# Four buffers in place of two for gathered rows and index columns in the layer loops of a graph network

## What was changed

`xg` and `idx` get four buffers (`DEPTH = 4`). VectorE copies the index columns four windows ahead, GpSimd's wait for a free row buffer refers to the window four back, and the loops over full windows on GpSimd, TensorE and VectorE have bodies of four windows; those of ScalarE and of the transfer queue still have two. The other buffers stay at two. To make room, the tiles used before the layers (`src_i`, `src_n`, `wgt_n`, `lo_t`, `hi_t`) share the memory of `segmax`, `den` and `num`, and the gathers of segment sums signal through the row buffers' semaphores.

```diff
+        DEPTH = 4
-            xg = [sb(f"xg{i}", [P, K, 2, D], F32, c) for i in range(2)]
+            xg = [sb(f"xg{i}", [P, K, 2, D], F32, c) for i in range(DEPTH)]
-            idx = [sb(f"idx{i}", [P, 2, K], I32, c) for i in range(2)]
-            idx_full = sb("idx_full", [P, FULLW + 2, 2, K], I32, c)
+            idx = [sb(f"idx{i}", [P, 2, K], I32, c) for i in range(DEPTH)]
+            idx_full = sb("idx_full", [P, FULLW + DEPTH, 2, K], I32, c)
...
-            src_i = sb("src_i", [ROWS, W], I32, c)
-            src_n = sb("src_n", [ROWS, W], F32, c)
+            src_i = segmax[0:ROWS, :].bitcast(I32)
+            src_n = den[0][0:ROWS, :]
...
-            Z0, ... = 2 * NG, ...
+            Z0, ... = DEPTH * NG, ...
+            dn_in = [xg_in[n // NG][n % NG] for n in range(MC)]
...
                         for k in range(NG * gt):
                             if k % gt == 0:
-                                g_.wait_ge(z_ps, NG * g + k // gt + 1 - NG * 2 + Z0)
+                                g_.wait_ge(z_ps, NG * g + k // gt + 1 - NG * DEPTH + Z0)
...
-                        with g_.Fori(0, FULL_PAIRS) as i:
-                            for b in range(2):
-                                window(l * LW + 2 * i + b, 2 * i + b, l, b)
+                        with g_.Fori(0, FULLW // DEPTH) as i:
+                            for b in range(DEPTH):
+                                window(l * LW + DEPTH * i + b, DEPTH * i + b, l, b)
...
-                        forward(g0, 0, l, 0)
-                        with pe.Fori(0, FULL_PAIRS - 1) as i:
-                            forward(g0 + 2 * i + 1, i, l, 1)
-                            back(g0 + 2 * i, 0)
-                            forward(g0 + 2 * i + 2, i + 1, l, 0)
-                            back(g0 + 2 * i + 1, 1)
+                        forward(g0, 0, l, 0, 0, 0)
+                        with pe.Fori(0, FULLW // DEPTH - 1) as i:
+                            for n in range(1, DEPTH + 1):
+                                forward(g0 + DEPTH * i + n, DEPTH // 2 * i + n // 2, l, n % 2, i + n // DEPTH, n % DEPTH)
+                                back(g0 + DEPTH * i + n - 1, (n - 1) % 2)
...
-                    def window(g, w, i, l, b, width=W):
+                    def window(g, w, i, l, b, place, width=W):
                         link = Chain(v, dve_step, g * STEPS)
                         v.wait_ge(l_ok, g + 1 + L0)
                         if width == W:
-                            next_lists(w + 2, b)
+                            next_lists(w + DEPTH, place)
```

More of the change, by code:

```diff
@@ L502, in gnn @@
             zT = sb("zT", [D2, MT * P], F32, c)
-            src_i = sb("src_i", [ROWS, W], I32, c)
-            src_n = sb("src_n", [ROWS, W], F32, c)
-            wgt_n = sb("wgt_n", [ROWS, W], F32, c)
+            src_i = segmax[0:ROWS, :].bitcast(I32)
+            src_n = den[0][0:ROWS, :]
+            wgt_n = den[1][0:ROWS, :]
             src_t = xin.rearrange("p t d -> p (t d)")[0:ROWS, 0:W]
-            lo_t = sb("lo_t", [ROWS, W], F32, c)
-            hi_t = sb("hi_t", [ROWS, W], F32, c)
+            lo_t = num[0][0:ROWS, :]
+            hi_t = num[1][0:ROWS, :]
             off_t = x_acc.rearrange("p t d -> p (t d)")[0:ROWS, 0:W]
@@ L512, in gnn @@
                 sem(n) for n in ("pads_ok", "in_lists", "list_step", "lists_ok", "out_lists", "fx_in", "lin_ok"))
-            xg_in = [[sem(f"xg_in{i}_{gr}") for gr in range(NG)] for i in range(2)]
+            xg_in = [[sem(f"xg_in{i}_{gr}") for gr in range(NG)] for i in range(DEPTH)]
             ea_in, rp_in, st_out = (
@@ L522, in gnn @@
                 sem(n) for n in ("carry_ok", "prow_ps", "pold_in", "pdiff_ok", "pexp_ok", "pnew_ok", "patched"))
-            dn_in = [sem(f"dn_in{i}") for i in range(MC)]
             hin_ok, hinT_ps, hinT_sb, y_ps, ysum_ok, yroot_ok, y_ok, yT_ps, zT_sb, o_ps = (
@@ L533, in gnn, with xg_count, dn_count @@
             LAST_LISTS = sum(E - h * HALF - FULLW * W - s * W // 2 > 0 for s in range(LAST) for h in range(2))
-            Z0, U0, L0, M0, S0, BP0, BS0, A0, D0 = 2 * NG, NG, 2, 2, 2, 2 * BU, BU + 1, 2, 1
+            Z0, U0, L0, M0, S0, BP0, BS0, A0, D0 = DEPTH * NG, NG, 2, 2, 2, 2 * BU, BU + 1, 2, 1
             PAIRS = LW // 2
             FULL_PAIRS = FULLW // 2
[L539 to L543, removed]
+            XG_LAYER = 32 * GT * FULLW // DEPTH + 32 * GT // 2 * LAST // DEPTH
+            dn_in = [xg_in[n // NG][n % NG] for n in range(MC)]
+            def xg_count(l, turn_, gt, n):
+                before = 32 * GT * turn_ if gt == GT else 32 * GT * FULLW // DEPTH
+                return l * (XG_LAYER + (16 * MT if n < MC else 0)) + before + 32 * gt
+            def dn_count(l):
+                return (l + 1) * (XG_LAYER + 16 * MT)
             def ea_count(l, i):
@@ L643, in _ @@
                     sp.sem_inc(tab_out, 16)
-                    load_lists(0, 0, 2)
+                    load_lists(0, 0, DEPTH)
                     load(0, 0, 0, True)
@@ L647, in _ @@
                     sp.wait_ge(pads_ok, 3)
-                    load_lists(2, 2, FULLW)
-                    load_lists(FULLW, 0, 2)
+                    load_lists(DEPTH, DEPTH, FULLW)
+                    load_lists(FULLW, 0, DEPTH)
                     load_small_lists()
@@ L730, in _ @@
                         g_.wait_ge(idx_last_in, 16 * LAST_LISTS)
-                        with g_.Fori(0, FULL_PAIRS) as i:
-                            for b in range(2):
-                                window(l * LW + 2 * i + b, 2 * i + b, l, b)
+                        with g_.Fori(0, FULLW // DEPTH) as i:
+                            for b in range(DEPTH):
+                                window(l * LW + DEPTH * i + b, DEPTH * i + b, l, b)
                         for s in range(LAST):
-                            window(l * LW + FULLW + s, None, l, s % 2, GT // 2, s)
+                            window(l * LW + FULLW + s, None, l, s, GT // 2, s)
                         for b in range(2):
@@ L747, in _, with forward @@
                     pe.sem_inc(back_ps, BP0)
-                    def forward(g, i, l, b, gt=GT):
+                    def forward(g, i, l, b, turn_, place, gt=GT):
                         pe.wait_ge(ea_in[b], ea_count(l, i))
@@ L766, in forward @@
                                       start=True, stop=True)
-                            pe.wait_ge(xg_in[b][gr], xg_count(l, i, gt))
+                            pe.wait_ge(xg_in[place][gr], xg_count(l, turn_, gt, NG * place + gr))
                             for j in range(gt):
                                 ins = pe.matmul(ps[gr][:, j * P:(j + 1) * P],
-                                                xg[b][:, gr * gt + j, :, :].rearrange("p h d -> p (h d)"), ident[:, :],
+                                                xg[place][:, gr * gt + j, :, :].rearrange("p h d -> p (h d)"), ident[:, :],
                                                 start=False, stop=True, skip_group_check=True)
@@ L789, in layer @@
                         g0 = l * LW
-                        forward(g0, 0, l, 0)
-                        with pe.Fori(0, FULL_PAIRS - 1) as i:
-                            forward(g0 + 2 * i + 1, i, l, 1)
-                            back(g0 + 2 * i, 0)
-                            forward(g0 + 2 * i + 2, i + 1, l, 0)
-                            back(g0 + 2 * i + 1, 1)
-                        forward(g0 + FULLW - 1, FULL_PAIRS - 1, l, 1)
-                        back(g0 + FULLW - 2, 0)
+                        forward(g0, 0, l, 0, 0, 0)
[3 more added lines that the diff above has]
+                                back(g0 + DEPTH * i + n - 1, (n - 1) % 2)
+                        for n in range(FULLW - DEPTH + 1, FULLW):
+                            forward(g0 + n, n // 2, l, n % 2, n // DEPTH, n % DEPTH)
+                            back(g0 + n - 1, (n - 1) % 2)
                         for s in range(LAST):
-                            forward(g0 + FULLW + s, FULL_PAIRS + s // 2, l, s % 2, GT // 2)
+                            forward(g0 + FULLW + s, FULL_PAIRS + s // 2, l, s % 2, None, s, GT // 2)
                             back(g0 + FULLW + s - 1, (s - 1) % 2, GT // 2 if s else GT)
@@ L1068, in _ @@
                         v.tensor_scalar(tcur[:, 1:2], tcur[:, 0:1], EPS, None, ALU.mult).then_inc(tcur_ok, 1)
-                        with v.Fori(0, FULL_PAIRS) as i:
-                            for b in range(2):
-                                window(l * LW + 2 * i + b, 2 * i + b, i, l, b)
+                        with v.Fori(0, FULLW // DEPTH) as i:
+                            for n in range(DEPTH):
+                                window(l * LW + DEPTH * i + n, DEPTH * i + n, DEPTH // 2 * i + n // 2, l, n % 2, n)
                         for s in range(LAST):
-                            window(l * LW + FULLW + s, FULLW + s, FULL_PAIRS + s // 2, l, s % 2, W // 2)
```

(3 more changed lines are left out.)

## The program it belongs to

```python
def _genconv(x, src, dst, ea, W1, b1, lg, lb, W2, b2, t):
    m = relu(x[src] + ea) + EPS
    logits = m * t
    mx = segment_max(logits, dst, num_segments=N)
    e = exp(logits - mx[dst])
    denom = segment_sum(e, dst, num_segments=N)
    alpha = e / denom[dst]
    agg = segment_sum(m * alpha, dst, num_segments=N)
    h = (agg + x) @ W1 + b1
    h = relu(_ln(h, lg, lb))
    return h @ W2 + b2

x = x @ encW + encb
ea = edge_attr @ eencW + eencb
x = _genconv(x, src, dst, ea, ..., t[0])
for i in range(1, 4):
    h = relu(_ln(x, normG[i], normB[i]))
    x = x + _genconv(h, src, dst, ea, ..., t[i])
x = relu(_ln(x, normG[0], normB[0])) @ linW + linb
# outside: added to the input, then a second, single pass that scatters
# h[dst] * edge_weight to src and is added too
```

## The kernel as it stood

| | us |
|---|---|
| median of 3 runs | 11310.62 |
| lowest, highest | 11303.45, 11312.82 |
| the profiled execution | 11303.96 |
| its span in the profile | 11302.2 |

### Its profile

One profiled execution on the slowest core, in us unless ns is written; L12 is line 12 of the kernel. 1 busy time (PEld: TensorE's weight loads), 2 busy tenths in 40 slices (PEclk: granted clock), 3 DMA queues, 4 the chain that ended last, 5 costly groups with the idle time before them and its releaser, 6 DMA issues. The chain is left out here.

```text
span 11302.2 us, 87122 instructions
## 1 busy us (share of the span) xinstructions
PE 5127.6 (45%) x22750; PEld 3578.4 (32%) x22750; DVE 5961.9 (53%) x8070; ACT 3008.5 (27%) x4424; POOL 6792.6 (60%) x6468
## 2 busy tenths in 40 slices
PE   2444344443333333333333334233333358888887
PEld 1333233332222222222222223222222245555554
DVE  4434344353444444444444545444445458888887
ACT  1222232232232323232332323233223331111110
POOL 4555555544656565555565654665656538888887
PEclk7666666666566566666666656566666669999998
DMA  4333333332333333323333332233333335555554
GB/s 123 109 97 109 99 98 109 97 114 64 97 99 99 95 103 94 103 67 95 94 104 94 104 94 83 79 103 93 104 94 104 92 96 97 91 96 97 92 97 83
DMA packets 780496, 1091.37 MB, mean 97 GB/s; under 512 B 501053, under 2 KB 543663, under 8 KB 778659
## 3 DMA queue, kind: packets, MB, share of 16 engines
q1 hardware_dynamic: 453902, 862.82, 22.4%
q0 software_dynamic: 322624, 224.55, 14.4%
q10 hardware_dynamic: 3916, 3.40, 0.1%
HBM read 610.39 MB, written 479.85 MB: 96 GB/s over the span
## 5 line engine op out<-in xcount | busy, mean ns | idle before, releaser
L723 POOL DMA_INDIRECT xg<-h_tab,idx x4992 | 4767.6, 955 | 3634.7 <-issue 2701.9
L972 DVE COPY idx<-idx_full 128x24 int32 x208 | 37.4, 180 | 4156.4 <-ACT zl L879 4153.0
L784 PE MATMUL turn<-ident,den 128*128 128x128 f32 x2592 | 489.7, 333 | 3345.4 <-ACT st_all L887 3268.7
L1277 POOL DMA_INDIRECT acc<-vm,tgt x1026 | 1596.1, 1556 | 378.3 <-issue 297.9
L875 ACT ACTIVATE u<-zl,attrB 128x512 f32<-128x512 f32 (+1 forms) x672 | 748.4, 1121 | 3421.8 <-remote 2965.3
L784 PEld LDWEIGHTS turn<-ident,den 128*128 128x128 f32 x2592 | 392.8, 220 | 3392.8 <-ACT st_all L887 3312.2
L769 PEld LDWEIGHTS zl<-ident,xg 128*128 128x128 f32 x5184 | 981.5, 257 | 1088.5 <-issue 962.7
L769 PE MATMUL zl<-ident,xg 128*128 128x128 f32 x5184 | 987.5, 339 | 571.5 <-issue 471.6
L765 PE MATMUL zl<-ea,attrW 128*128 128x512 f32 (+1 forms) x1008 | 756.2, 844 | 804.6 <-DVE rx L985 738.7
L887 ACT ACTIVATE st_all<-turn 128x512 f32<-128x512 f32 (+1 forms) x1344 | 745.3, 577 | 410.2 <-PE turn L784 325.7
L1526 DVE TENSOR_TENSOR spreadz<-turn,hi_hot 128x2560 f32<-128x2560 f32 x270 | 762.5, 2824 | 65.4 <-ACT gh L1411 26.6
(11 more groups left out here) (258 smaller groups left out, 7285.8 us busy)
## 6 DMA issues: line engine op xcount, KB each, us to landing
sums<-st_all SPq DMA_DIRECT2D x208, 1536.0 KB
ea<-feat SPq DMA_DIRECT2D x158, 768.0 KB
srcB<-src_flat SPq DMA_DIRECT2D x108, 768.0 KB
rp<-run_pen SPq DMA_DIRECT2D x210, 384.2 KB
xg<-h_tab,idx POOLq DMA_INDIRECT x4992
run_head<-zeros SPq DMA_DIRECT2D x216, 192.0 KB
hd<-run_head SPq DMA_DIRECT2D x108, 384.0 KB
ea<-in_edge_attr_dram SPq DMA_DIRECT2D x104, 384.0 KB
```

The lines of the kernel that those rows point to most:

```text
L723: g_.indirect_dma_start(xg[b][:, k, h, :], None, h_tab[:, :], bass.IndirectOffsetOnAxis(ap=idx[b][:, h, k:k + 1] if small is None else idx ...
L784: ins = pe.transpose(ps[6 + (b + r) % 2][:, j * P:(j + 1) * P], sum_v[:, gr * gt + j, :], ident[:, :])
L1277: g_.indirect_dma_start(acc[i][:, :], bass.IndirectOffsetOnAxis(ap=tgt[b][:, t_:t_ + 1], axis=0), vm[b][:, t_, :], None, compute_op=ALU.ad ...
```

## Forecast, written ahead of the run

The prediction took gather issue on GpSimd, 30.2 us per full window, as the new limit: 11311 us less 7.8 x 200 = 1560 us gives 9750 us, plus some 70 us for late rows, so 9820 us, between 9650 and 11000.

## Measured

The kernel now needs 0.95% more time.

The changed kernel takes 11417.83 us (11408.03 to 11426.7), the kernel before, in the same comparison, 11309.78 us (11303.45 to 11316.52). The ratio is 1.0095, with a 95% interval from 1.0082 to 1.0108. The predicted 9820 us and the whole range were missed, and the sign with them.

What follows compares the result with a forecast made beforehand.

Steps and rivals of the forecast that it cites:

- Neither the copy nor a free buffer holds the gather back: GpSimd in full windows: columns copied four windows ahead, a row buffer for each, so gathers no longer wait; about 1560 us saved.
- the 8 us that GpSimd waits in each window: Layer loops: after 24 gathers GpSimd idles about 8 us in a closed loop, until VectorE's index copy releases the next gather.
- 7.8 us off nearly every full window: Full windows fall from 38.0 to 30.2 us; about 200 of 208 count, 1560 us in all.
- The limit of 30.2 us per window: Full windows: issue of 24 gathers, 1.26 us apart, becomes the limit, 30.2 us in place of 38.0 us.
- slack: TensorE has a window's last zl matmuls 15 us after the first gather, so it was called not full.
- what did not fit: Weak step: ScalarE waits until 4 us after the current batch; if something else holds it, little is gained.
- The gain that the prediction sought: Whole kernel: 11311 us down to 9820 us, from gathers no longer held back; chance of faster 0.80.
- The way to a slower time: Four-window loop bodies stall at jumps back, 8 us in each of 52 passes, nothing gained: 11730 us; chance of slower 0.12.

## Review

### Why the prediction was wrong

**The main cause.** The changed kernel is 0.95% slower because four row buffers let GpSimd issue the gathers of six windows in one unbroken run at the start of each layer (five in the first), where the kernel before issued those of three, and in such a run TensorE gets on slowly and its signals reach ScalarE late. With the longer code and all buffers kept, but gathers held to the order of before, the kernel took 11349.08 us against 11340.88 us, a ratio of 1.0011. So of the 0.95% about 0.84 come from the order of the gathers, and 0.11 from the code and everything else (two comparisons, each with about 0.1 of uncertainty). In the traces the first two windows of a layer grow from about 101 us to 167 us, 265 us over four layers, and the last windows, whose rows are already there, give 169 us back.

The change has two halves, and they pull in opposite directions. All four combinations were timed in the changed code, as ratios to the kernel before:

| | rows two windows ahead | rows four ahead |
|---|---|---|
| index columns two ahead | 1.0011 | 1.0147 |
| index columns four ahead | 0.9497 | 1.0095 (the change) |

The deeper index columns alone are worth 5%. The looser limit on the rows alone costs 1.4%, though there only the half windows could really be gathered further ahead. Both together lose the gain.

**"Neither the copy nor a free buffer holds the gather back": this step failed.** The prediction took the 8 us that GpSimd waits in each window for a cause. It is an effect. A window uses up one set of rows, so GpSimd, once it has filled any number of buffers, gets one free per window and then waits for the other engines. With four buffers it waited 8.00 us for the same copy, and the 44 middle windows of layers 1 to 3 took 1671 to 1672 us, within 5 us of before. The copy for the window four ahead still stands right behind `zl`, so it lets the gathers go at the same point as the copy for the window two ahead did. The forecast also took 7.8 us off nearly every full window, those of the first layer among them, which take 44 us and have pauses of 14 us.

**The limit of 30.2 us per window failed with it.** The prediction saw that TensorE starts its last turning matmuls 15 us after the first gather and took the rest as slack. It also named what did not fit: the rows should have landed, yet ScalarE waits until 4 us after the run of gathers. It gave that too little weight. The slack was not there: with rows four windows ahead, the third `u` started 19.4 us after TensorE's last group, and 4.2 us after the last gather had been issued. The profile's row of a matmul doesn't show this. As the Trainium skill says in "Perfetto Trace Analysis", § Per-instruction lifecycle, the end of a TensorE instruction in a profile is an estimate and the signal's way comes after it. This trace agrees that the signal can come well behind that end: the last group ends at 5152.29 + 1.05 = 5153.34 by the profile, and the `u` that waits for its signal starts at 5171.69, 18.4 us later.

**What a window costs.** In layers 1 to 3 it is the time of its gathers plus a tail behind them, and not the larger of the gathers and the rest. With all gathers it is 30.2 us and 7.8 us; with half of them left out (15.1 us less) the steady window was 22.2 us, 15.8 us less, and the kernel took 8072.65 us. A window without gathers, at the end of a layer, takes 20 us, the time of the other engines. That they stand nearly still in the second half of a run is why the time doesn't fall to that of GpSimd.

**The size of a run matters.** A run of 24 gathers is followed by a pause of 8 us, a run of 48, with the rows four ahead and the columns two, by one of 20 us (two windows in 80.2 us, where two single ones take 76). The run of 144 at a layer's start takes 182 us; the first two windows take 167 us in it, and 26 us of pause follow. With the index columns copied early and rows four windows ahead, the kernel took 11603.18 us (ratio 1.0229), its later layers mostly in pairs of windows with runs of 40 or 48 gathers; with the columns four ahead and the rows held to two, so that gathers go by groups as TensorE frees them, it took 10791.9 us (ratio 0.9497). The gain that the prediction sought was there at somewhat over a third of its size (573 of 1490 us), in the earlier release by the deeper index columns and not in the row buffers.

**The way to a slower time was the wrong one.** The prediction's path to a slower kernel was stalls at the jumps of the longer loop bodies, 8 us in each of 52 passes, up to 11730 us. The instruction queues do move more (45 and 50 packets where the page before has 20 and 34, 1.15 MB for 0.61 MB). "Runtime: NRT & Kernel Launch" of the Trainium skill, § Instruction fetch mechanics, describes such fetches in blocks of 16 KiB and says that a jump out of the loaded blocks costs a stall. One of the two queues agrees with the size (0.74 MB in 45 packets are 16 KB each), the other does not (0.41 MB in 50 packets are 8 KB each). But all of it, with the rest of the code, is worth 8 us here, 0.11%, not 400 us.

**What stays open.** Why TensorE is slow in a long run was not found. The time goes with its instructions and not with its signals. Every group has one signal. A group of 20 instructions took 27 to 29 us, and one of 8 took 10.5 to 11.2 us. One of 12, with half of the turning matmuls left out, took 16.1 us. These are 1.3 to 1.4 us for each, an estimate from the counts of matmuls and weight loads. So the work itself seems to be late, behind starts that the profile puts early, but no run shows where it waits. The kernel with half of the turning matmuls left out took 11497.43 us as a whole and won nothing, because GpSimd then ran two windows' gathers together. That the rate of the gathers decides is borne out by one run, where they were 2.09 us apart and all signals of full windows prompt; a small GpSimd operation stood between the gathers there, so the rate was not changed alone. No run changed the bytes or the rows per gather.

### What to carry to other kernels

When an engine waits a constant time per round for a buffer, look first at what ends the round. If prefetched data are already there, more buffers only lengthen the burst at the start. Check whether the consumers go slower while the prefetch runs: compare rounds with and without it (here 20 us and 38 us), and compare the start of an engine's reader with the start of its own row. If they do, limit the run-ahead and release transfers in small groups. Here index columns four windows ahead with rows held to two were 5% faster, and the same columns with rows four ahead 0.95% slower. Change the depth of each buffer by itself, since one can hide what the other gives.

### What the runs showed of the hardware

- In a long unbroken run of indirect gathers 1.26 us apart, ScalarE saw one of TensorE's groups of four transposes only every 10.5 to 11.2 us, in place of every 0.9 us, and a group of `zl` every 27 to 29 us. It went with the number of TensorE instructions, about 1.3 to 1.4 us for each.
- The signals of ScalarE were prompt in the same run. More than 120 us into it, VectorE's copy began at 2798.13, 0.18 us after `zl` ended (2796.32 + 1.63), and TensorE's matmuls at 2807.00, 0.05 us after ScalarE ended (2806.35 + 0.60).
- The delay isn't there in the first part of a run: the first `u` of a window, 11 to 12 us after the first gather, starts 0.04 us after TensorE's group (5149.24 against 5147.29 + 1.91). The delay ends about 4 us after a run of 24, but only 20 us after a run of 144 (2856.9 to 2877.1).
- With the same gathers 2.09 us apart, and a small GpSimd operation between them, the delay was gone in all 624 `u` of full windows.
